# Two buffers for the further one-hots, counted matmuls in place of drains, and group sums on ScalarE

## The diff under test

It makes three edits. The further one-hots alternate between two buffers, chosen by a register that is XORed with 1280 on both engines; the matmuls take their weights at that register's address. The drains go: a tiny matmul behind the further visits signals that the block is full, and waits on a unit's drain become waits on the count of the finished product (`products_done`). ScalarE makes the per-source sums of weights and of counts of groups 0 to 8, each tile by itself, with an activation that accumulates; for the counts a sum takes the place of the maximum. Group 9 stays on VectorE.

```diff
-        more = [gr(NT * 64, TP).bitcast(BF16) for _ in range(MORE)]
+        more = arena[0:TP, _g[0]:_g[0] + 2 * NT * 64].bitcast(BF16)
...
+        def products_done(eng, u):
+            if u < 3:
+                eng.wait_ge(dn_full, DJ[(("q", 11), ("k", NT - 1), ("v", NT - 1))[u]] + 1)
+            else:
+                eng.wait_ge(mx_full, MJ[UNIT_LAST[u]] + 1)
...
                 with pe.Fori(lo + VIS, hi, MORE) as c:
-                    for i in range(MORE):
-                        pe.wait_ge(more_ready, pe.snap(mores) + 1)
-                        visit(more[i], c + i, False).then_inc(more_used, 1)
-                        pe.reg_add(mores, mores, 1)
-                pe.drain().then_inc(blk_full, 1)
+                    at_side = pe.snap(side, min_val=0, max_val=128 * NT)
+                    pe.wait_ge(more_ready, pe.snap(mores) + 1)
+                    visit(lambda t: more[:, bass.ds(at_side + 128 * t, 128)], c, False).then_inc(more_used, 1)
+                    pe.reg_add(mores, mores, 1)
+                    pe.reg_alu(side, side, 128 * NT, ALU.bitwise_xor)
+                pe.matmul(ps[0:2, 3 * (b % 2) + 2, 256:258], lhsT=pre_flat[:, 0:2], rhs=pre_flat[:, 0:2], start=False,
+                          stop=False, skip_group_check=True).then_inc(blk_full, 1)
...
-            dve.sem_inc(more_used, MORE)
+            dve.sem_inc(more_used, 2)
...
                 if b % 4 == 0 and g >= 2:
+                    dve.wait_ge(groups_summed, 2 * NT * (g - 1))
...
                 with dve.Fori(lo + VIS, hi, MORE) as c:
-                    for i in range(MORE):
-                        dve.wait_ge(more_used, dve.snap(mores) + 1)
-                        one_hot(more[i], c + i, b).then_inc(more_ready, 1)
-                        dve.reg_add(mores, mores, 1)
+                    at_side = dve.snap(side, min_val=0, max_val=128 * NT)
+                    dve.wait_ge(more_used, dve.snap(mores) + 1)
+                    one_hot(more[:, bass.ds(at_side, 128 * NT)], c, b).then_inc(more_ready, 1)
+                    dve.reg_add(mores, mores, 1)
+                    dve.reg_alu(side, side, 128 * NT, ALU.bitwise_xor)
...
-                if b >= 5 and b % 4 == 1:
-                    dve.wait_ge(w_reduced, b - 1)
-                    group_sums((b - 5) // 4)
-                if b >= 7 and b % 4 == 3:
-                    group_tops((b - 7) // 4)
...
+            def group_sums(g, tiles):
+                act.wait_ge(w_reduced, 4 * g + 4)
+                act.wait_ge(cnt_copied, 4 * g + 4)
+                for t in tiles:
+                    m = NT * g + t
+                    if m >= 2:
+                        act.wait_ge(groups_summed, 2 * (m - 2) + 1)
+                    act.activation(unread[m % 2], wst[g % 2][:, t, :], ACT.Copy, accum_out=rs[:, g, t:t + 1])\
+                        .then_inc(groups_summed, 1)
+                    counts = CT[:, t, 128 * g:128 * g + 128]
+                    act.activation(counts, counts, ACT.Copy, accum_out=rm[:, g, t:t + 1])\
+                        .then_inc(groups_summed, 1)
...
+                if b >= 5 and b % 4:
+                    group_sums((b - 5) // 4, GROUP_TILES[(b - 5) % 4])
...
             def unit_done():
                 n.unit += 1
-                pe.drain().then_inc(w_used, 1)
```

More of the change, by code:

```diff
@@ L125 @@
 MORE = 1
+GROUP_TILES = [range(0, 4), range(4, 7), range(7, 10)]
 LEAST = VIS + MORE
@@ L159 @@
 MJ = {name: j for j, name in enumerate(MIX)}
+UNIT_LAST = ([None, None, None, ("wo", NT - 1), ("fd", NT - 1)]
+             + [(f"{w}{l}", NT - 1) for l in range(3) for w in (("wp", "wr", "wl") if l else ("wr", "wp", "wl"))]
+             + [(f"d{e}", NT - 1) for e in range(E0)]
+             + [("q", 11), ("k", 11), ("v", NT - 1), ("g", NT - 1), ("p", NT - 1), ("hd", NT - 1), ("sd", NT - 1)])
 class Counts:
@@ L425, in program @@
               BC[0:TP, 1, 526:526 + NT * 64].bitcast(BF16)]
-        more = [gr(NT * 64, TP).bitcast(BF16) for _ in range(MORE)]
-        iota_s = gr(NT * 64).bitcast(I16)
-        srcx = gr(NCP, TP)
+        more = arena[0:TP, _g[0]:_g[0] + 2 * NT * 64].bitcast(BF16)
+        gr(NT * 64)
         dlow = gr(NCH, TP).bitcast(BF16).rearrange("p (c two) -> p c two", two=2)
@@ L431, in program @@
         hbf = [gr(NCH, TP).bitcast(BF16).rearrange("p (c two) -> p c two", two=2) for _ in range(2)]
+        iota_s = gr(NT * 64).bitcast(I16)
+        srcx = gr(NCP, TP)
         assert _g[0] <= AT_ZERO
@@ L452, in program @@
         rm = small[0:TP, LG0 + 260:LG0 + 260 + NG * NT].rearrange("p (g t) -> p g t", g=NG)
+        unread = [small[0:TP, LG0 + 64 * i:LG0 + 64 * i + 64].bitcast(BF16) for i in range(2)]
         kvx = BC[:, 0, 0:KC * 130].rearrange("p (c h e) -> p c h e", c=KC, h=2)
@@ L475, in program @@
         w_ready = sem("w_ready")
-        w_used = sem("w_used")
         rows_loaded = sem("rows_loaded")
@@ L503, in program @@
         out_stored = sem("out_stored")
+        groups_summed = sem("groups_summed")
         oh_ready = sem("oh_ready")
@@ L2304, in graph_pe @@
             pe.reg_mov(mores, 0)
+            side = pe.alloc_register("pe_side")
+            pe.reg_mov(side, 0)
             def turn_part(g, i, b):
@@ L2342, in graph_pe, with visit @@
                     pe.wait_ge(w_reduced, b - 1)
-                def visit(buffer, c, start):
+                def visit(part, c, start):
                     for t in range(NT):
                         last = pe.matmul(ps[:, 3 * (b % 2) + t // 4, 128 * (t % 4):128 * (t % 4) + 128],
-                                         lhsT=buffer[:, 128 * t:128 * t + 128], rhs=pre_flat[:, bass.ds(c * 128, 128)],
+                                         lhsT=part(t), rhs=pre_flat[:, bass.ds(c * 128, 128)],
                                          start=(start and t % 4 == 0), stop=False, skip_group_check=True)
@@ L2352, in graph_pe @@
                     pe.wait_ge(oh_ready, VIS * b + i + 1)
-                    visit(oh[i], lo + i, i == 0).then_inc(oh_used, 1)
+                    visit(lambda t: oh[i][:, 128 * t:128 * t + 128], lo + i, i == 0).then_inc(oh_used, 1)
                 with pe.Fori(lo + VIS, hi, MORE) as c:
-                    for i in range(MORE):
-                        pe.wait_ge(more_ready, pe.snap(mores) + 1)
-                        visit(more[i], c + i, False).then_inc(more_used, 1)
-                        pe.reg_add(mores, mores, 1)
-                pe.drain().then_inc(blk_full, 1)
+                    at_side = pe.snap(side, min_val=0, max_val=128 * NT)
[5 more added lines that the diff above has]
+                          stop=False, skip_group_check=True).then_inc(blk_full, 1)
                 if b == 0:
@@ L2634, in graph_dve @@
             dve.reg_mov(mores, 0)
+            side = dve.alloc_register("dve_side")
+            dve.reg_mov(side, 0)
             def one_hot(buffer, c, b):
@@ L2723, in graph_dve @@
             group_tops(NG - 1)
+            dve.wait_ge(groups_summed, 2 * NT * (NG - 1))
             settle()
@@ L2749, in split_high @@
                 if u:
-                    act.wait_ge(w_used, u)
+                    products_done(act, u - 1)
                 act.activation(wH[unit_slot(u)], wraw, ACT.Copy).then_inc(unit_high, 1)
@@ L2871, in graph_act @@
             load_rows(rows_loaded, "mg1", "mbe1", "mb2")
+            act.wait_ge(groups_summed, 2 * NT * (NG - 1))
             for t in range(NT):
@@ L2906, in _ @@
                         sp.wait_ge(staged_out[i], 16 * NT)
-                    sp.wait_ge(w_used, 3)
+                    products_done(sp, 2)
                     for t in range(NT):
@@ L2959, in _ @@
             store_rows(0)
-            sp.wait_ge(w_used, len(UNITS) - 1)
+            products_done(sp, len(UNITS) - 2)
             load_bank(0, 6)
@@ L2968, in _ @@
             sp.wait_ge(mx_full, MJ[("su", 5)] + 1)
-            sp.wait_ge(w_used, len(UNITS))
+            products_done(sp, len(UNITS) - 1)
             for e in range(0, E, 2):
@@ L3031, in _ @@
                 else:
-                    pool.wait_ge(w_used, u - 1)
+                    products_done(pool, u - 2)
                 if u in (5, 9, 12, 15):
@@ L3286, in fetch_w1 @@
                 elif q:
-                    dve.wait_ge(w_used, len(UNITS))
+                    products_done(dve, len(UNITS) - 1)
                 else:
```

## What the kernel has to compute

```python
# _sage_conv, three times
h = jax.nn.relu(x @ Wp.T + bp)
agg = jax.ops.segment_sum(h[src], dst, num_segments=N)
cnt = jax.ops.segment_sum(jnp.ones((src.shape[0],)), dst, num_segments=N)
agg = agg / jnp.maximum(cnt, 1.0)[:, None]
...
# _L1_gnn_ref
exp_e = jnp.exp(weighting_gate - m)
row_sum = jax.ops.segment_sum(exp_e, src, num_segments=n_nodes)
atten_e = exp_e / (row_sum[src] + 1e-06)
out0 = jax.ops.segment_sum(atten_e[:, None] * Mfeat[dst], src, num_segments=n_nodes)
out1 = jax.ops.segment_sum(atten_e[:, None] * Mfeat[src], dst, num_segments=n_nodes)
...
valid = (row_sum > 0)[:, None]
```

## Baseline

| what | value |
| --- | --- |
| median of 3 runs (lowest, highest) | 1545.96 us (1545.82, 1550.25) |
| the profiled execution: its own time, its span | 1551.38 us, 1549.7 us |
| mean granted TensorE clock in it | 0.972 |
| busy: TensorE, VectorE, ScalarE, GpSimd | 1431.0, 1022.3, 486.5, 328.0 us |
| one-hot matmuls (L2346), first to last start | 59.7 to 315.3 us, 213 visits |
| one-hots in the loop from 59 to 317 us (L2637) | 131 + 39 + 39, means 565, 626 and 548 ns |
| group sums and group maxima on VectorE in it (L2647, L2650) | 9 + 9 of 1480 ns |
| reduction of the weights out of PSUM (L2661) | 40 of 1150 ns |

### One profiled run, no edit

The page is one execution under the profiler, slowest core; times in us unless marked ns, Lnnn a source line. Parts: engine busy times, 40 slices in busy tenths (PEclk is TensorE's granted clock), DMA queues, the critical chain, the costliest instruction groups (busy, mean ns, idle before and its releaser), DMA issues.

```text
span 1549.7 us, 24167 instructions
## 1 busy us (share of the span) xinstructions
PE 1431.0 (92%) x9041; PEld 1200.5 (77%) x9041; DVE 1022.3 (66%) x1835; ACT 486.5 (31%) x918; POOL 328.0 (21%) x208
## 2 busy tenths in 40 slices
PE   5798987888999999999999899999899999989898
PEld 4787777776788877887887778887687879768797
DVE  7878777878983585249636666666626463665687
ACT  4423111131231221113013423324522520444575
POOL 1000002135303003101300122131111402304686
PEclk9999999898999999999999999999999999999999
DMA  5212223342132002001100101001000094616743
GB/s 169 75 56 95 96 95 135 133 146 92 60 125 80 28 1 75 28 0 67 61 28 1 55 28 55 28 28 55 27 28 28 31 251 103 243 46 209 202 94 45
DMA packets 52285, 123.96 MB, mean 80 GB/s; under 512 B 8561, under 2 KB 28936, under 8 KB 45038
## 3 DMA queue, kind: packets, MB, share of 16 engines
q1 hardware_dynamic: 19200, 74.15, 14.4%
q10 hardware_dynamic: 23117, 38.00, 7.7%
q0 software_dynamic: 9856, 10.28, 3.6%
HBM read 92.87 MB, written 40.22 MB: 86 GB/s over the span
## 4 chain that ended last, share of the span: by engine, by line
PE 75%; DVE 11%; DMA 5%; ACT 3%; issue 3%; POOL 1%; DVEq 1%; ACTq 0%; SPq 0%; PEldq 0%; PEld 0%; POOLq 0%
PE ps L666 9%; PE ps L667 9%; PE ps L668 9%; PE ps L2346 6%; PE ps L720 4%; PE ps L722 4%; PE ps L677 4%; PE ps L678 4%; PE ps L679 4%; PE ps L3160 3%; DMA arena<-d_kv 3%; PE ps L1017 2%; PE ps L2251 2%; DVE XL L1517 1%; PE ps L2253 1%
## 5 line engine op out<-in xcount | busy, mean ns | idle before, releaser
L666 PE MATMUL ps<-wslot,XH 128*125 128x512 f32 (+1 forms) x520 | 203.2, 391 | 6.6 <-DVE XL L1517 5.0
L667 PE MATMUL ps<-wslot,XH 128*125 128x512 f32 (+1 forms) x520 | 202.0, 388 | 0.0
L668 PE MATMUL ps<-wslot,XL 128*125 128x512 f32 (+1 forms) x520 | 201.7, 388 | 0.0
L3041 POOL CAST wslot<-arena 128x2048 fp32r<-128x2048 f32 x25 | 47.6, 1905 | 694.9 <-PEq L3128 352.8
L677 PE MATMUL ps<-XH,wslot 128*128 128x500 f32 (+1 forms) x336 | 123.1, 366 | 14.6 <-DVE XL L1517 7.6
L2346 PE MATMUL ps<-arena 125*128 x1330 | 96.6, 228 | 29.9 <-DVE arena L2637 21.8
L720 PE MATMUL ps<-CTr,Hhi 125*128 125x500 f32 (+1 forms) x360 | 122.2, 354 | 0.8 <-issue 0.8
L666 PEld LDWEIGHTS ps<-wslot,XH 128*125 128x125 f32 x520 | 97.2, 187 | 32.2 <-DVE XL L1517 5.9
L678 PE MATMUL ps<-XH,wslot 128*128 128x500 f32 (+1 forms) x336 | 122.0, 363 | 0.0
L679 PE MATMUL ps<-XL,wslot 128*128 128x500 f32 (+1 forms) x336 | 121.1, 361 | 0.0
L1522 DVE TENSOR_TENSOR arena<-ps,arena 125x512 f32<-125x512 f32 x140 | 91.4, 685 | 44.1 <-PE ps L668 43.4
(11 more groups left out here) (469 smaller groups left out, 3067.1 us busy)
## 6 DMA issues: line engine op xcount, KB each, us to landing
arena<-in_units SPq DMA_DIRECT2D x29, 1024.0 KB, 4.8
arena<-in_units SPq DMA_DIRECT2D x8, 2048.0 KB, 8.3
d_w<-arena ACTq DMA_DIRECT2D x10, 625.0 KB
d_wt<-arena ACTq DMA_DIRECT2D x10, 625.0 KB, 4.1
rows<-in_rows ACTq DMA_DIRECT2D x22, 256.0 KB, 3.8
d_kv<-V SPq DMA_DIRECT2D x20, 250.0 KB
arena<-d_kv SPq DMA_DIRECT2D x20, 250.0 KB
arena<-d_wt ACTq DMA_DIRECT2D x2, 2187.5 KB
```

Source lines behind the costliest of these rows:

```text
L666: pe.matmul(o, lhsT=xh[:, k, s], rhs=H4[:, k, 0:nw], start=k == 0, stop=False, skip_group_check=True)
L667: pe.matmul(o, lhsT=xh[:, k, s], rhs=L4[:, k, 0:nw], start=False, stop=False, skip_group_check=True)
L668: last = pe.matmul(o, lhsT=xl[:, k, s], rhs=H4[:, k, 0:nw], start=False, stop=k == K - 1, skip_group_check=True)
```

## Timing with the edit

New time over old: 1.0056, so slower.

The kernel with the change takes 1552.1 us (median of 9 runs, 1550.49 to 1562.51); before it takes 1545.82 us (9 runs). The ratio is 1.0056, with a 95% interval of 1.0035 to 1.0077: slower by 0.56%. Forecast were 1536 us, in a range from 1517 to 1554.

A forecast was written before the change was run, and what follows sets the result against it. In the loop over 40 blocks, one-hot matmuls and the VectorE work that makes them were taken to set the pace; 1546 - 26 + 13 + 3 = 1536 us, 1517 to 1554 us in 8 of 10 cases.

The forecast's parts named there:

- 26 us taken away: Loop and unit drains outside: waits on one-hots 15 us, drains 5 and 2 us, clock 4 us, together 26 us.
- the register term: Further visits in the block loop: ten register operations each, partly hidden, add 0.25 us for each of 53, 13 us.
- The strongest way to the other side: Loop: register operations in line with matmuls, 34 us, and late ScalarE copies, only waits return: 1557 us; slower had 0.24.
- ScalarE's late copies: In the loop, part of the 1557 us case: ScalarE's copies come late, so that only the waits come back.
- 15 us for the waits on one-hots: Block loop: a second buffer gives back 15 of the 21.8 us in which TensorE waits for one-hots.
- 7 us for the drains: Empty pipeline at drains: 5 us back from the loop's 40 drains, 2 us from the unit drains outside.
- ScalarE's 3 us behind the loop: Behind the last block: six activations stand ahead of the attention's first activation, 3 us more on the path.
- The 4 us that fewer gaps were to give back: Second stretch of the loop, clock 0.89: fewer gaps give back half of the clock lost, 4 us.

## Afterwards

### Why the prediction was wrong

The forecast was a gain of 10 us: 26 us taken away, 13 us added by register operations and 3 us by ScalarE behind the loop. The kernel became 6 us slower (1552.1 for 1545.8 us). The main cause is the ten register operations in each further visit (ten matmuls over a one-hot of the alternating buffers, 53 times in the loop over the blocks). With one register address for all ten matmuls of a visit, and so one operation in place of ten, the changed kernel takes 1513.87 us, 38 us less; the loop is 36.2 us shorter (231.8 for 268.0 us).

**The step that failed: the size of the register term.** The prediction saw that ten addresses would need ten operations, and charged 0.25 us for each of 53 visits, 13 us, since part would be hidden. The ten operations alone, with one buffer and the drains as before, made the loop 25.3 us longer than one operation did (281.1 for 255.8 us), 0.48 us a visit, about their own 10 x 46 ns = 0.46 us. In the change they cost 36.2 us, 0.68 us a visit, because there they also keep the second buffer from closing the gap between two visits.

For the first further visit of a block the charge was about right: its ten loads take 0.9 us in place of 0.60 us, so part is hidden. What it missed is the rest. With one operation for ten matmuls the loads of a visit start 0.056 us apart (0.60 us for ten, less 0.10 us for the last, over nine steps); with ten operations those of most second visits start (1.29 - 0.10) / 9 = 0.13 us apart, 0.7 us more for a visit. Then the turn of the loop, 0.86 us between two further visits, and 0.35 us in place of 0.1 us ahead of the block's last matmul (13.9 and 4.2 us for 40) stand in the open. With 40 first and 13 later visits that is, as an estimate from these rows, 40 x 0.3 + 13 x 0.7 + 13 x 0.86 + 40 x 0.25 = 12 + 9 + 11 + 10 = 42 us, of which 36.2 us show in the loop, as other waits grew. My reading is that the sequencer runs ahead of the engine with one operation and no longer does with ten.

The strongest way to the other side put the operations in line with the matmuls, at 34 us, and was held to be the less likely one. That its price and its sum of 1557 us lie near the measured ones is partly luck: it took 64 ns for an operation, where the ten take 46 ns each; ScalarE's late copies, its other half, were no cause; and the sum takes off all 26 us, though by its words only the 15 us of waits come back, which gives 1546 - 15 + 34 + 3 = 1568 us. A row that was at hand spoke for it: an operation of 55 to 74 ns is as long as the pitch of 56 ns between two matmuls.

The Trainium skill, "Perfetto Trace Analysis", section "Sequencer Loop", says that a sequencer reads one instruction at a time, pushes engine instructions into a queue and starts control instructions itself. By that, the register operations take the sequencer's turns between matmuls, and the trace agrees: 530 of them run on TensorE's sequencer, and the loads of later visits start 0.13 us apart in place of 0.056 us. In the Trainium skill, "TensorE: Matmul & The Clock Gate", section "Wait — 56ns, not 53.3ns?", matmuls of 128 columns take about 55.6 ns from start to start at 2.4 GHz. The visits with one operation agree, at 56 ns.

**What the change takes away came near in sum and not in its parts, which is partly luck.** 26 us were forecast, less ScalarE's 3 us. With one address the changed kernel is 30.8 us faster than before (1513.87 for 1544.66 us). The parts: 15 us for the waits on one-hots. Added to the change with one buffer at a fixed address, the second buffer gave 17 us (1530.66 to 1513.87 us), and TensorE's wait for one-hots fell from 27.2 to 11.9 us, but only where nothing else fills the gap that it opens. With ten operations that wait fell even to 2.0 us, and the gap was filled by the sequencer (0.86 us for 1.03 us before). 7 us for the drains, 5 us in the loop and 2 us outside: replaced alone they gave 12 us by the medians (1532.15 for 1544.41 us). The share outside was too small. The part behind the loop became 8.6 us shorter, and of the eight kernels profiled here the four that drain behind each weight matrix take 1230 to 1238 us for it, the four that don't 1220 to 1225 us. The loop became 8.4 us shorter, but its granted clock rose from 0.94 to 0.97 as well, so that the drains' own share is not shown.

**ScalarE's 3 us behind the loop did not come.** Attention's first activation starts 330.10 - 326.92 = 3.2 us after its first matmul with the change, and 320.38 - 316.81 = 3.6 us before it. The timeline of ScalarE there, before:

```profile
317.09 3.25 ACTq L2790 DMA_DIRECT2D rows<-in_rows  x3
320.38 0.43 ACT L2861 ACTIVATE small<-ps,small 125x8 f32<-125x8 f32 x2 [3.72 <-issue]
```

And with the change:

```profile
327.28 0.31 ACT L2863 ACTIVATE small<-arena 125x128 bf16<-125x128 f32 x1 [0.50 <-ACT arena L2850]
...
327.73 0.36 ACTq L2807 DMA_DIRECT2D rows<-in_rows  x1
...
328.12 1.39 ACTq L2807 DMA_DIRECT2D rows<-in_rows  x1
...
328.96 0.19 ACT L2866 ACTIVATION_READ_ACCUMULATOR arena<-arena 125x1 f32 x1
329.54 0.46 ACTq L2807 DMA_DIRECT2D rows<-in_rows  x1
330.10 0.42 ACT L2893 ACTIVATE small<-ps,small 125x8 f32<-125x8 f32 x2 [0.96 <-ACT arena L2866]
```

Before, ScalarE waited while its three DMAs were issued; now the six sums, 1.9 us from 327.28 to 329.15 us, run under the same issues. With the sums moved to ScalarE and nothing else changed the kernel takes 1542.61 us, not to be told from before (1544.41 us, ratio 0.9971 to 1.0005). So moving VectorE's sums out of the way of the block starts, to which I had put some 10 us of TensorE's waits, is worth little by itself. The 13.8 us in which VectorE waits for ScalarE's copies in the changed kernel are no cause: with the same sums but a fixed address they are 2.6 us, with one address for ten matmuls 3.1 us.

**The clock** is no part of the loss: the mean granted clock of the loop is 0.94 before and 0.95 with the change. The 4 us that fewer gaps were to give back through it came at most in part, as the second stretch rose from 0.89 to 0.93 only. In the changed kernel with one address for each visit it is 0.99, so up to some 11 of the 36.2 us may have come back through the clock (0.05 x 268.0 - 0.01 x 231.8, an estimate). Of the 25.3 us that ten operations cost with one buffer it is up to some 7, by loop clocks of 0.93 and 0.95 (0.07 x 281.1 - 0.05 x 255.8).

Left open: two buffers at ten right addresses with fewer register operations; no run has them. The two kernels with one address read one tile's one-hot ten times, so their times are prices and not versions. It also stays open whether the number of operations was all that held the sequencer back, or whether an instruction's register operand adds a little; the kernel before with one register address for each visit, at a ratio of 1.0019 (0.9998 to 1.0041), leaves at most 0.4% for that.

### What to carry to other kernels

A buffer chosen by a register cost a register operation here for each instruction that read it at another offset, 530 for two buffers; count them against the pitch of the matmuls, which was 56 ns here and became 0.09 to 0.13 us with an operation of 46 ns at each. Before a wait is taken away, ask what would stand there if it ended at once: the round trip of 1.03 us was hiding a turn of the sequencer of nearly the same length. Price the parts of a bundled change one by one: here one part cost 38 us and hid that the change without it gains 31 us.

### What the runs showed of the hardware

Ten register operations of 46 ns among the ten matmuls of a visit cost 0.48 us a visit with one buffer (25.3 us in the loop) and 0.68 us with two (36.2 us). The second is more than their own 0.46 us, since the loop's turn (0.86 us) and its exit (0.35 us) also came into the open. With one operation for ten matmuls two visits, a turn of the loop between them, ran back to back, 20 loads in 1.24 us.

29 drains of TensorE behind weight matrices cost some 9 us (1232.9 to 1224.3 us behind the loop), about 0.3 us each, against waits on counted matmuls.

An activation of 128 columns that accumulates took 295 ns and its accumulator's read 189 ns, 180 times. The two don't add up: the read runs under the end of its activation and the start of the next, and the activations start 0.29 us apart. From the timeline of the kernel with the change:

```profile
150.21 0.29 ACT L2866 ACTIVATE arena<-arena 125x128 int16<-125x128 int16 x1
150.41 0.19 ACT L2866 ACTIVATION_READ_ACCUMULATOR arena<-arena 125x1 f32 x1
...
150.50 0.29 ACT L2863 ACTIVATE small<-arena 125x128 bf16<-125x128 f32 x1
```
